# ScalarE writes the mixed value buffer, the shifted rows travel in two transfers, key norms are rooted apart from query norms, with new orders of work

## What was changed

ScalarE copies each value bank twice from PSUM, once half of its rows into `v_mixed` and once whole into `v`; the four transfers per step are gone. The transfer of the shifted rows is cut into 112 and 15 rows. GpSimd raises the 16 key sums first and the 16 query sums in a second operation; each half has a semaphore of its own, and the reduction of the next squares waits for the clamped copy `ssc` in place of the rooted result. The query scale is made by an entry of its own ("scale queries"), into PSUM for VectorE's reader and by a copy into SBUF for ScalarE's. All four orders of the engines are new.

```diff
+SHIFT = 112
...
 DVE_SLOTS = [
...
-    [("invert", 0, 2), ("row stats", 0, 2)],
-    [("low outputs", 0, 5), ("norm keys", 1, 1), ("xt", 0, 0), ("mask", 0, 2), ("norm rows", 0, 2),
-     ("low outputs", 0, 4), ("qk", 0, 0), ("invert", 0, 2), ("xnt", 0, 2), ("mask", 0, 1), ("qk", 1, 0),
...
-    [("invert", 0, 1), ("norm keys", 0, 0), ("wo", 1, 1), ("up", 0, 2)],
+    [("invert", 0, 5), ("low rows", 0, 3), ("qk", 2, 1), ("mask", 0, 4), ("qk", 3, 1), ("gate", 0, 3),
+     ("gate", 1, 3), ("low outputs", 0, 6), ("gate", 2, 3), ("mask", 0, 3), ("invert", 0, 4), ("wo", 1, 2),
+     ("norm keys", 0, 1), ("qk", 4, 1), ("up", 0, 3), ("mask", 0, 2), ("invert", 0, 3), ("low outputs", 0, 5),
+     ("scale queries", 0, 1), ("qk", 5, 1), ("up", 1, 3), ("invert", 0, 2), ("low outputs", 0, 4), ("mask", 0, 1),
...
+    [("low hidden", 2, 3), ("low outputs", 0, 5)],
+    [("mask", 0, 3), ("wo", 2, 2), ("add ffn", 0, 3), ("invert", 0, 3), ("wo", 3, 2), ("norm keys", 1, 1),
+     ("scale queries", 1, 1), ("row stats", 0, 2), ("xt", 0, 0), ("mask", 0, 2), ("low outputs", 0, 5),
...
+    ps_qsc = ctx.enter_context(nc.psum_tensor("ps_qsc", [P, PAIRS, 4], F32))
...
             pe.wait_ge(v_moved, 4 * m + (2 if p < 4 else 4))
-            pe.wait_ge(mixed_in[p // 4], 32 * (m + 1))
+            pe.wait_ge(v_mixed_ready, 4 * m + (2 if p < 4 else 4))
...
-            ve.scalar_tensor_tensor(out=nbias[:, r, :], in0=mx[:, r, :], scalar=-1.0, in1=qsc[:, p, :],
+            dve.wait_ge(scale_kept, 2 * m + (1 if p < 4 else 2))
+            ve.scalar_tensor_tensor(out=nbias[:, r, :], in0=mx[:, r, :], scalar=-1.0, in1=ps_qsc[:, p, :],
...
                 if t == 0 and which == 0 and (idx >= 4 or later(m)):
-                    dve.wait_ge(rn_ready, 2 * m + (1 if idx >= 4 else 0))
+                    dve.wait_ge(rn_part, 2 * m + (1 if idx >= 4 else 0))
...
         def norm_keys(m, c):
 
-            dve.wait_ge(rn_ready, 2 * m + c + 1)
+            dve.wait_ge(rnk_ready, 2 * m + c + 1)
...
+        def scale_queries(m, c):
+
+            dve.wait_ge(rn_ready, 2 * m + c + 1)
             if later(m):
                 dve.wait_ge(exp_done, PAIRS * (m - 1) + 4 * (c + 1))
-            ve.tensor_scalar(qsc[:, 4 * c:4 * c + 4, :], rn[:, 0, :].rearrange("p (a b) -> p a b", a=4), QKS, None,
-                             ALU.mult).then_inc(qsc_ready, 1)
+            ve.tensor_scalar(ps_qsc[:, 4 * c:4 * c + 4, :], rn[:, 0, :].rearrange("p (a b) -> p a b", a=4), QKS, None,
+                             ALU.mult).then_inc(scale_kept, 1)
+            dve.wait_ge(scale_kept, 2 * m + c + 1)
+            ve.tensor_copy(qsc[:, 4 * c:4 * c + 4, :], ps_qsc[:, 4 * c:4 * c + 4, :]).then_inc(qsc_ready, 1)
...
-            dve.wait_ge(shift_in, 16 * (m + 1))
+            dve.wait_ge(shift_in, 32 * (m + 1))
...
-                sc.copy(v[:, t, c * 512:(c + 1) * 512], bank_[:]).then_inc(v_moved, 1)
+                cols = slice(c * 512, (c + 1) * 512)
+                own = slice(HALF, P) if t == 0 else slice(0, HALF)
+                sc.copy(v_mixed[own, cols], bank_[own, :]).then_inc(v_mixed_ready, 1)
+                sc.copy(v[:, t, cols], bank_[:]).then_inc(v_moved, 1)
...
             if later(i):
+                pool.wait_ge(kn_ready, 2 * i)
+            gp.tensor_tensor(rn[:, 1, :], ssc[:, 1, :], minus_half[:, 0:16], ALU.pow).then_inc(rnk_ready, 1)
+            if later(i):
                 pool.wait_ge(qsc_ready, i)
-            gp.tensor_tensor(rn[:].rearrange("p a b -> p (a b)"), ssc[:].rearrange("p a b -> p (a b)"), minus_half[:],
-                             ALU.pow).then_inc(rn_ready, 1)
+            gp.tensor_tensor(rn[:, 0, :], ssc[:, 0, :], minus_half[:, 0:16], ALU.pow).then_inc(rn_ready, 1)
...
-            sp.dma_start(v_mixed[0:HALF, cols], v[0:HALF, 1, cols]).then_inc(mixed_in[c], 16)
-            sp.dma_start(v_mixed[HALF:P, cols], v[HALF:P, 0, cols]).then_inc(mixed_in[c], 16)
...
-                sp.dma_start(shifted[1:P, :], y[0:P - 1, bass.ds(sample(m) * TILES * DIM + DIM + P, P)]).then_inc(shift_in, 16)
+                second = bass.ds(sample(m) * TILES * DIM + DIM + P, P)
+                sp.dma_start(shifted[1:SHIFT + 1, :], y[0:SHIFT, second]).then_inc(shift_in, 16)
+                sp.dma_start(shifted[SHIFT + 1:P, :], y[SHIFT:P - 1, second]).then_inc(shift_in, 16)
```

More of the change, by code:

```diff
@@ L48 @@
 PE_SLOTS = [
[L49 to L60, removed]
+    [("qk", 4, 1)],
@@ new lines @@
+    [("up", 0, 3), ("tr", 2, 1), ("weigh values", 0, 5), ("scores", 0, 2), ("tr", 3, 1), ("turn probs", 0, 4),
+     ("qk", 5, 1), ("up", 1, 3), ("tr", 4, 1), ("scores", 0, 1), ("weigh values", 0, 4)],
+    [],
+    [("turn probs", 0, 5), ("qk", 6, 1), ("up", 2, 3), ("qk", 7, 1)],
+    [("weigh values", 0, 6), ("scores", 0, 3), ("turn probs", 0, 5), ("v", 0, 1), ("w2", 0, 3),
+     ("weigh values", 0, 5), ("scores", 0, 2), ("turn probs", 0, 4), ("wo", 2, 2), ("w2_last", 0, 3), ("v", 1, 1),
+     ("wo", 3, 2), ("tr", 5, 1), ("v", 2, 1), ("v", 3, 1), ("xt", 0, 0), ("turn probs", 0, 3),
+     ("weigh values", 0, 4), ("scores", 0, 1), ("tr", 6, 1), ("tr", 7, 1), ("qk", 0, 0), ("weigh values", 0, 3),
+     ("scores", 0, 0)],
@@ L61 @@
+    [("xnt", 0, 2)],
+    [("qk", 1, 0), ("turn probs", 0, 4), ("wo", 0, 1), ("qk", 2, 0), ("weigh values", 0, 4), ("scores", 0, 1),
+     ("tr", 0, 0), ("turn probs", 0, 3), ("qk", 3, 0), ("weigh values", 0, 3), ("gate", 0, 2), ("gate", 1, 2),
+     ("turn probs", 0, 2), ("gate", 2, 2), ("tr", 1, 0), ("scores", 0, 0)],
+    [("wo", 1, 1)],
 ]
 DVE_SLOTS = [
-    [("mask", 0, 1), ("low outputs", 0, 4), ("qk", 5, 1), ("low hidden", 0, 3)],
-    [("up", 1, 3), ("low outputs", 0, 4), ("invert", 0, 2), ("low hidden", 1, 3), ("up", 2, 3), ("mask", 0, 1),
-     ("low hidden", 2, 3)],
@@ L66 @@
-    [("mask", 0, 1), ("invert", 0, 2), ("qk", 6, 1), ("add ffn", 0, 3), ("low outputs", 0, 4), ("invert", 0, 1),
-     ("qk", 7, 1)],
-    [("low outputs", 0, 4), ("mask", 0, 1), ("wo", 2, 2), ("wo", 3, 2)],
-    [("invert", 0, 2), ("row stats", 0, 2)],
-    [("low outputs", 0, 5), ("norm keys", 1, 1), ("xt", 0, 0), ("mask", 0, 2), ("norm rows", 0, 2),
-     ("low outputs", 0, 4), ("qk", 0, 0), ("invert", 0, 2), ("xnt", 0, 2), ("mask", 0, 1), ("qk", 1, 0),
-     ("wo", 0, 1), ("invert", 0, 1), ("low rows", 0, 2), ("qk", 2, 0), ("low outputs", 0, 3), ("qk", 3, 0),
-     ("gate", 0, 2), ("mask", 0, 0), ("gate", 1, 2)],
@@ L74 @@
-    [("gate", 2, 2), ("low outputs", 0, 3), ("mask", 0, 0), ("invert", 0, 1), ("qk", 4, 0)],
-    [("invert", 0, 1), ("norm keys", 0, 0), ("wo", 1, 1), ("up", 0, 2)],
+    [],
+    [("invert", 0, 5), ("low rows", 0, 3), ("qk", 2, 1), ("mask", 0, 4), ("qk", 3, 1), ("gate", 0, 3),
+     ("gate", 1, 3), ("low outputs", 0, 6), ("gate", 2, 3), ("mask", 0, 3), ("invert", 0, 4), ("wo", 1, 2),
+     ("norm keys", 0, 1), ("qk", 4, 1), ("up", 0, 3), ("mask", 0, 2), ("invert", 0, 3), ("low outputs", 0, 5),
+     ("scale queries", 0, 1), ("qk", 5, 1), ("up", 1, 3), ("invert", 0, 2), ("low outputs", 0, 4), ("mask", 0, 1),
+     ("qk", 6, 1), ("up", 2, 3), ("low hidden", 0, 3), ("low hidden", 1, 3), ("mask", 0, 0), ("low outputs", 0, 3),
+     ("invert", 0, 1)],
@@ L76 @@
+    [("qk", 7, 1)],
+    [("invert", 0, 2)],
+    [("low hidden", 2, 3), ("low outputs", 0, 5)],
+    [("mask", 0, 3), ("wo", 2, 2), ("add ffn", 0, 3), ("invert", 0, 3), ("wo", 3, 2), ("norm keys", 1, 1),
+     ("scale queries", 1, 1), ("row stats", 0, 2), ("xt", 0, 0), ("mask", 0, 2), ("low outputs", 0, 5),
+     ("norm rows", 0, 2), ("qk", 0, 0), ("low outputs", 0, 4), ("xnt", 0, 2), ("mask", 0, 1), ("invert", 0, 2),
+     ("wo", 0, 1), ("qk", 1, 0)],
+    [],
+    [("low outputs", 0, 5)],
 ]
@@ L77 @@
 ACT_SLOTS = [
[L78 to L91, removed]
+    [("move turned", 0, 6), ("exponentials", 0, 4), ("high outputs", 0, 6), ("xnt", 0, 3), ("qk", 2, 1),
+     ("tr", 0, 1), ("move turned", 0, 5), ("high outputs", 0, 5), ("qk", 3, 1), ("exponentials", 0, 3),
+     ("move turned", 0, 4), ("tr", 1, 1), ("gelu", 0, 3), ("qk", 4, 1), ("exponentials", 0, 2)],
@@ new lines @@
+    [("tr", 2, 1), ("tr", 3, 1), ("high outputs", 0, 5), ("qk", 5, 1), ("move turned", 0, 4), ("exponentials", 0, 2),
+     ("tr", 4, 1), ("high outputs", 0, 4), ("move turned", 0, 3), ("up", 0, 3), ("qk", 6, 1), ("exponentials", 0, 1),
+     ("qk", 7, 1), ("high outputs", 0, 3), ("up", 1, 3), ("move turned", 0, 2), ("exponentials", 0, 0), ("up", 2, 3),
+     ("move turned", 0, 1), ("high outputs", 0, 2), ("v", 0, 1)],
+    [("exponentials", 0, 0), ("v", 1, 1), ("tr", 5, 1), ("v", 2, 1), ("xt", 0, 0)],
@@ L92 @@
+    [("v", 3, 1), ("high outputs", 0, 3)],
+    [("move turned", 0, 3), ("tr", 6, 1)],
+    [("tr", 7, 1), ("qk", 0, 0), ("high outputs", 0, 4)],
+    [("exponentials", 0, 3)],
+    [("qk", 1, 0)],
 ]
 POOL_SLOTS = [
+    [((17, 18), 3, 0), ("rotate", 5, 1)],
     [],
-    [],
[L96 to L107, removed]
```

(28 more changed lines are left out.)

## The computation

```python
for i in range(DEPTH):                      # 6 blocks
    x = attn_layer(shift_tokens(x), Wqkv[i], q_scale[i], k_scale[i], Wo[i]) + x
    x = ffn_layer(shift_tokens(x), ln_g[i], ln_b[i], W1[i], b1[i], W2[i], b2[i]) + x

def shift_tokens(t):                        # second half of the channels, one token later
    a, s = jnp.split(t, 2, -1)
    s = jnp.pad(s, ((0, 0), (1, 0), (0, 0)))[:, :-1]
    return jnp.concatenate([a, s], -1)

def attn_layer(x, Wqkv, qs, ksc, Wo):       # 16 heads of 64
    q, k, v = jnp.split(x @ Wqkv, 3, -1)    # and split into heads
    q = l2norm(q) * qs                      # t / max(norm(t), 1e-12)
    k = l2norm(k) * ksc
    q, k = rotate(q), rotate(k)             # rotary tables, cut here
    out = local_attention(q, k, v)          # windows of 64 queries on 128 keys, softmax
    return out @ Wo
...
```

## Baseline

| | before |
|---|---|
| time, median of 3 runs | 3707.76 us |
| profiled execution | 3706.57 us, span 3704.6 us |
| TensorE matmul busy | 3310.7 us (89%) |
| TensorE weight load busy | 2810.1 us (76%) |
| VectorE busy | 2821.8 us (76%) |
| ScalarE busy | 2414.4 us (65%) |
| GpSimd busy | 2278.0 us (61%) |
| mean granted TensorE clock | 0.967 |
| TensorE busy from 1500 to 2000 us | 465.58 of 500 us |

### Profiler output for the unedited kernel

The page is one execution under the profiler, slowest core; times in us unless marked ns, Lnnn a source line. Parts: engine busy times, 40 slices in busy tenths (PEclk is TensorE's granted clock), DMA queues, the critical chain, the costliest instruction groups (busy, mean ns, idle before and its releaser), DMA issues. The chain is left out here.

```text
span 3704.6 us, 94033 instructions
## 1 busy us (share of the span) xinstructions
PE 3310.7 (89%) x30208; PEld 2810.1 (76%) x30208; DVE 2821.8 (76%) x8838; ACT 2414.4 (65%) x6736; POOL 2278.0 (61%) x1931
## 2 busy tenths in 40 slices
PE   7994899989999899999999999999989999859978
PEld 5773788877888787877778877878777877747768
DVE  6993778787878777787878787878777877758954
ACT  6882667666666666666666666666666666638942
POOL 5764655587555876556875568755687655437520
PEclk9997999999999999999999999999999999979999
DMA  2101000011000111001110001100011000011000
GB/s 67 49 24 34 19 21 10 24 42 48 12 19 10 49 39 28 13 16 34 44 34 14 18 26 49 32 19 9 27 43 44 15 16 16 8 53 30 13 5 20
DMA packets 51208, 101.16 MB, mean 27 GB/s; under 512 B 7728, under 2 KB 16128, under 8 KB 50816
## 3 DMA queue, kind: packets, MB, share of 16 engines
q1 hardware_dynamic: 38928, 58.90, 5.6%
q0 software_dynamic: 12144, 40.66, 4.0%
HBM read 54.46 MB, written 4.19 MB: 16 GB/s over the span
## 5 line engine op out<-in xcount | busy, mean ns | idle before, releaser
L650 ACT ACTIVATE probs<-probs,nbias,qsc 128x128 f32<-128x128 f32 x1536 | 739.7, 484 | 84.7 <-DVE nbias L451 83.0
L813 POOL TENSOR_TENSOR qk_tok<-qk_tok,rot_tmp 128x512 f32<-128x512 f32 x384 | 526.9, 1372 | 339.3 <-DVE rot_tmp L498 332.4
L806 POOL TENSOR_TENSOR probs<-probs,rinv 128x512 f32<-128x512 f32 x384 | 435.4, 1135 | 471.7 <-DVE rinv L436 469.6
L247 PE MATMUL ps_mm<-wh,xth 128*128 128x512 f32 x1152 | 494.6, 429 | 103.0 <-DVE y L472 78.8
L824 POOL TENSOR_TENSOR rn<-ssc,minus_half 128x32 f32<-128x32 f32 x96 | 523.5, 5453 | 8.7 <-POOL ssc L820 1.5
L249 PE MATMUL ps_mm<-wh,xtl 128*128 128x512 f32 x1152 | 464.4, 403 | 0.0
L248 PE MATMUL ps_mm<-wl,xth 128*128 128x512 f32 x1152 | 463.6, 402 | 0.0
L670 ACT ACTIVATE squares<-ps_mm 128x512 f32<-128x512 f32 x384 | 229.9, 599 | 278.1 <-PE ps_mm L249 196.7
L446 DVE CUSTOM_DVE_ANT_0 probs<-ps_sim,mask 128x128 f32<-128x128 f32 x1536 | 350.5, 282 | 64.4 <-PE ps_sim L399 64.2
L492 DVE TENSOR_TENSOR qk_tok<-ps_mm,rope 128x512 f32<-128x512 f32 x384 | 264.3, 688 | 119.6 <-ACT squares L670 118.2
L247 PEld LDWEIGHTS ps_mm<-wh,xth 128*128 128x128 f32 x1152 | 222.9, 193 | 166.3 <-DVE y L472 90.1
(11 more groups left out here) (259 smaller groups left out, 10019.6 us busy)
## 6 DMA issues: line engine op xcount, KB each, us to landing
raw<-in_stack_w POOLq DMA_DIRECT2D x98, 256.0 KB, 3.0
v_mixed<-v SPq DMA_DIRECT2D x192, 128.0 KB, 2.3
ycur<-y SPq DMA_DIRECT2D x48, 256.0 KB, 2.3
raw<-in_stack_w POOLq DMA_DIRECT2D x33, 228.0 KB, 2.8
a_raw<-in_stack_w POOLq DMA_DIRECT2D x16, 256.0 KB, 3.0
shifted<-y SPq DMA_DIRECT2D x48, 63.5 KB
c_raw_int<-in_ffn_w POOLq DMA_DIRECT2D x9, 256.0 KB, 3.0
y<-in_x SPq DMA_DIRECT2D x8, 256.0 KB, 2.7
```

The lines of the kernel that those rows point to most:

```text
L247: pe.matmul(out, lhs_h, rhs_h, start=start, stop=False, **kw)
L650: mm = sc.activation(probs[:, r % 2, c, :], probs[:, r % 2, c, :], ACT.Exp, bias=nbias[:, r, c:c + 1], scale=qsc[:, p, c:c + 1], accum_out ...
L806: gp.tensor_tensor(probs[:, r % 2], probs[:, r % 2], rinv[:, r, :].unsqueeze(2).broadcast_to([P, BLOCKS, P]), ALU.mult).then_inc(normed, 1)
L813: gp.tensor_tensor(qk_tok[:, which, t, :], qk_tok[:, which, t, :], rot_tmp[:], ALU.add).then_inc(qk_rotated, 1)
```

## A guess before measuring

The prediction took TensorE to set the pace, with its idle time to be won: 3.7 us per step, 176 us over 48 steps. Counting half, 3707.8 - 88 = 3620 us, with a range from 3545 to 3712 us.

## On the chip

The edit saved 7.5% of the run time.

The changed kernel takes 3429.47 us (median of 4 runs, 3428.3 to 3431.39) against 3708.48 us beside it: a ratio of 0.9247, 95% interval 0.9231 to 0.9263. That is 279 us, over half as much again as the whole idle time that the prediction had added up.

A forecast was written before the change was run, and what follows sets the result against it.

The forecast's parts named there:

- the whole idle time that the prediction had added up: TensorE's two waits per step, before the weighing of values and before a projection: 3.7 us per step, 176 us over 48.
- The wait named issue: TensorE's 35.2 us in 17 waits before the weighing of values, laid to late shifted rows holding VectorE; most should go.
- The new place of the low outputs: In the new order a low-outputs entry comes ahead of the statistics, expected to help remove most of TensorE's first wait.
- The wait for the projection's sum: TensorE's 27.0 us in 17 waits before a projection, laid to key scaling behind the 5.45 us power; should go.
- The mixed transfers are not what TensorE waits for: Claim that replacing the mixed transfers removes no TensorE wait and costs ScalarE four copies per step, at most 2.4 us.
- The feared cost of ScalarE's copies: Slower case: copies delay release of the projection banks and no old wait goes, 48 x 2.4 us, giving 3821 us.
- half of the 176 us: Share of TensorE's idle time counted as gain, 88 us, because new orders were expected to bring waits of their own.

## Review

### Why the prediction was wrong: one wait read rightly, one in part, and the sum halved without a row to show for it

The main cause of the 279 us: twice per step TensorE stood behind VectorE. The first time VectorE waited for one late transfer. The second time it was busy with work that the old order put ahead of the output projection's sum, and in about a quarter of the steps it had waited for the GpSimd power besides. The change takes both waits away and then, by the new orders, nearly all that stays. TensorE's idle time from 1500 to 2000 us fell from 34.4 to 3.3 us, which is 181 us over the 48 steps.

- "The wait named issue belongs to the shifted rows, which hold VectorE, whose order holds TensorE" was right. With nothing but two transfers of 112 and 15 rows in place of one of 127, the time fell to 3590.77 us; the rows landed 2.0 us after issue, where the statistics had come 5.0 us after it, and TensorE's wait ahead of the weighing of values was gone. The new place of the low outputs, on which the prediction also leaned, was not needed for this. The Trainium skill, "DMA: Bandwidth & Descriptors", section "Why a DMA increments its semaphore by 16 and not by 1", says that a transfer uses the largest number of DMA engines, up to 16, that divides the slowest dimension on both of its sides, and names 127 partitions as a case of one engine. The 5.0 and 2.0 us agree with it, and so does the DMA share of 0.06, one sixteenth, from 1820 to 1822 us, while the 127 rows were under way.
- "The wait for the projection's sum comes from the power, by way of the key scaling" was right in part. The sum did stand behind the key scaling. But between 500 and 2900 us VectorE waited for the power in only 11 steps, 9.8 us in all; TensorE waited 41 times for the sum, 67.9 us, and before the other 30 of these waits the power had ended when VectorE came to it. What the prediction did not see is the query scale, which took 1.24 us on VectorE ahead of the sum; read from the trace, some 10 us of this wait are the power's. With the keys rooted first and the query scale moved behind the sum, under the old orders, the time fell to 3641.34 us and this wait to 18 us. Under the new orders without the split, VectorE waited 81 us for the power, so there the split counts for more.
- "The mixed transfers are not what TensorE waits for" was right. The full change with those transfers put back took 3431.12 us, against 3429.47 us. The feared cost of ScalarE's copies was put at 48 x 2.4 us and 3821 us (2.4 stands for 2.36 there; with 2.4 it is 3823 us). Something of it may be real under the old orders: all mechanisms took 3561.54 us there, the two useful ones without the copies and without the query scale's way through PSUM 3531.17 us. Under the new orders the copies are hidden, though ScalarE is busy 74% of the span and not 65%.
- The step that failed: "an order that is new throughout brings waits of its own, so I count half of the 176 us". No row stood behind that half. The two useful parts together gave 176 us under the old orders, with their share of the clock; that this is the very number of the whole idle time is chance. With all mechanisms in place, the new orders took another 132 us (from 3561.54 to 3429.47 us). On balance they did not bring waits: TensorE's idle time from 500 to 2900 us was 79 us with the old tables and 18 us with the new ones.
- A term was missing. Behind many of these waits TensorE ran at 1.2 GHz in place of 2.4 GHz: 85 us between 500 and 2900 us before, 51 us with the two transfers alone, 58 us with the keys rooted first and the query scale moved, about 14 us with both and none after. At half rate the 85 us cost some 51 us over the 48 steps. The prediction's whole 176 us and this term would have given 3481 us; with the idle time as measured, 181 us, it is 3476 us. The other 47 us are a remainder, put down to small delays between matmuls that the busy time hides; with all mechanisms under the old orders there was no such remainder, so they came with the new ones.
- The new orders alone are not the cause. With the old mechanisms under them the kernel took 3640.74 us: VectorE still waited 95 us for the shifted rows and 81 us for the power, and TensorE waited behind it at other places.

That the waits cause the half clock is read from the traces and not shown; no run changed the clock by itself. The sum of the idle time does not decide it: with the new orders alone TensorE was idle for 152 of 2400 us and at half clock for 20.5 us, with the two transfers alone idle for 99 us and at half clock for 51 us. Which of the many moved entries gives how much of the orders' 132 us was not tried, nor was the query scale's way through PSUM by itself, nor the split of the power without the moved query scale.

### What to carry to other kernels

When the busiest engine waits on an in-order engine, look at what that engine does in that time, even where the profile names no releaser: whether it waits itself, as here for one transfer, or is busy with work that could stand later, as here with the query scale. Where the row says that a wait goes, count all of it and also the slower clock behind it, unless a row shows where the next wait would stand. And put each part of a change back by itself: the part that gave this one its name, ScalarE's copies, gained nothing here.

### What the runs showed of the hardware that was not expected

A transfer of 127 rows of 512 bytes held its reader until 5.0 us after its issue; the same rows as 112 and 15 landed 2.0 us after theirs. A GpSimd power of 32 columns took 5.45 us, one of 16 columns 2.92 us and one of 2 columns 1.01 us, so cutting it in two cost 0.37 us. VectorE's query scale of 16 columns into SBUF took 0.16 us in 49 of 96 half steps and 1.24 us in the other 47, each time with its end 0.03 us behind that of a GpSimd multiplication; written to PSUM in the changed kernel it never took over 0.18 us. And waits of TensorE of 2.06 and 2.54 us were enough to be followed by half clock, in some steps and not in others.
